# The last stage moved into the experts' block, with accumulating stores

## The chip, the core and the metric

The kernel runs on one core of a Trainium2 chip. A core has five engines that run their own instruction streams and meet through semaphores: TensorE (PE), VectorE (DVE), ScalarE (ACT), GpSimd (POOL) and SyncE (SP, which here only issues transfers), and 16 DMA engines that all queues share. The metric is the device time of one execution in microseconds.

## What is computed

A block with 8 batches of 512 tokens, 256 features: two attention layers and a mixture of 8 experts, each with a layer norm behind it and a residual around it. What matters for the change is the end:

```python
    xs = x.reshape(-1, x.shape[-1])
    gate_logits = xs @ gate_w
    topw, sel = jax.lax.top_k(gate_logits, K)           # K = 2
    topw = jax.nn.softmax(topw)
    comb = (jax.nn.one_hot(sel, E) * topw[..., None]).sum(axis=1)
    out = jnp.zeros_like(xs)
    for i in range(E):                                   # E = 8
        h = jax.nn.silu(xs @ w1[i]) * (xs @ w3[i])
        out = out + comb[:, i:i + 1] * (h @ w2[i])
...
    x = x + _layernorm(_L0_attn_ref(_layernorm(x), ...))
    x = x + _layernorm(_L0_ffn_ref(_layernorm(x), ...))
```

So each token's row of the experts' result is a sum of two experts' rows; it is normalised over its 256 features, and the residual `x` (called `x1` in the kernel) is added.

## The kernel before

The program has three stages, each a block of its own (a program part that all engines enter and leave together).

**attend** runs attention for all batches, written out by hand as a sequence of half steps `HALVES`. Behind each batch's second layer comes its *tail*: the layer norm, the residual (tile `Xres`, stored to the scratch tensor `x1` by SP, line 495), the router, and a rank of each token among the rows of its expert (`tail_6`, lines 1000 to 1026; `base` holds, for each expert, the next free row of its region). POOL scatters each token's row into the scratch tensor `xs`, one region of rows per expert (line 552). At the end DVE works out a table of tiles from the counts (`tile_table`, lines 197 to 258): which expert and which rows each tile of 256 rows has, expert after expert. `ends[e]` is the number of tiles up to and with expert e, `nt[e]` the number of its own. SP meanwhile stores zeros to `ys`, pads to `xs` (line 514) and loads the first weights.

**experts** (from line 1079) is one loop over tiles, three unrolled, on every engine (helper `tiles`). For tile j: SP gathers its 256 rows two tiles ahead (`load_x`, line 1186) and loads the next tile's weights where its expert changes (`load_weights`); PE multiplies in split precision (lines 1256, 1266), ACT takes the high parts of the weights (line 1305) and applies silu (line 1344), DVE multiplies and takes low parts (lines 1406 to 1410); ACT evacuates the result with each row's weight (line 1328, with f = 3 of the next tile, or behind the loop for the last one); POOL adds the rows into the scratch tensor `ys` in DRAM with two indirect DMAs of 128 rows of 1 KB (line 1218), an accumulate, always waiting for the tile before to have landed. Ahead of the tiles SP also loads all of `x1` back into SBUF (line 1192, 4 MB).

**combine** (from line 1419) is the last stage, in a ring of four buffers, over the 8 batches: SP loads a batch of `ys` (512 KB, line 1452), DVE takes batch-norm statistics (lines 1517, 1521), ACT works out the reciprocal deviation with Ln and Exp (lines 1463, 1465), DVE the shift (line 1503), ACT normalises the four 128-row parts (line 1473), DVE adds the residual from SBUF (line 1509), and ACT issues the plain store to `out` (line 1480).

The order of POOL's work in one tile:

```python
            def tile(j, r, s):
                pool.wait_ge(dest_ready, j + 1)
                pool.wait_ge(y_read, j + 1)
                if not (isinstance(j, int) and j == 0):

                    pool.wait_ge(y_out[(s - 1) % UNROLL], STORE * (r + 1 if s else r))
                pool.sem_inc(passed_g, 1)
```

Of the kernel before, what the change touches and what calls it, by code (L numbers as in the profile page):

```python
# [15 lines left out]
F32 = mybir.dt.float32  # L16
# [8 lines left out]
P = 128  # L25
# [171 lines left out]
def tile_table(nc, dve, A, sb, done):  # L197
# [16 lines left out]
    round_f = sb("round_f", [P, 1])  # L214
    steps = Steps(dve, done, 99, 0)
# [36 lines left out]
    did(v.tensor_copy(round_i[:, :], round_f[:, :]))  # L252
    did(v.tensor_scalar(expert_f[:, :], expert_f[:, :], float(E - 1), None, ALU.min))
# [7 lines left out]
def attend(nc, A, dram):  # L261

    with ExitStack() as ctx:
# [151 lines left out]
        def _(sp):  # L415
# [404 lines left out]
        def _(dve):  # L820
# [179 lines left out]
            def tail_6(b):  # L1000
# [15 lines left out]
                v.tensor_copy(Ff[:, :, TOKEN], token2[:, :])  # L1016
                ts.did(v.tensor_copy(Ff[:, :, SECOND], slot_f[:, :, 1]))
# [61 lines left out]
def experts(nc, A, dram):  # L1079


    with ExitStack() as ctx:
# [30 lines left out]
        ys = sb("ysb", [P, UNROLL, MT // P, D])  # L1113

# [10 lines left out]
        dest_v, dest_ready, x1_in = sem("dest_v"), sem("dest_ready"), A["x1_in"]  # L1125
# [3 lines left out]
        passed_g, passed = sem("epassed_g"), sem("epassed")  # L1129
# [35 lines left out]
        def _(sp):  # L1165
# [13 lines left out]
            def load_x(j, r, s):  # L1179
                if not (isinstance(r, int) and r == 0):  # L1180
# [11 lines left out]
            sp.dma_start(A["x1"][:, :, :].rearrange("p (b t) n -> p b (t n)", t=TT),  # L1192
                         dram["x1"].rearrange("(b p t) n -> p b (t n)", p=P, t=TT)).then_inc(x1_in, 16)
# [12 lines left out]
            sp.sem_inc(passed, 1)  # L1206

        @block.gpsimd
        def _(pool):
            def tile(j, r, s):  # L1210
                pool.wait_ge(dest_ready, j + 1)
                pool.wait_ge(y_read, j + 1)
                if not (isinstance(j, int) and j == 0):

                    pool.wait_ge(y_out[(s - 1) % UNROLL], STORE * (r + 1 if s else r))
                pool.sem_inc(passed_g, 1)
                for m in range(MT // P):
# [9 lines left out]
            pool.sem_inc(passed_g, 1)  # L1227
# [67 lines left out]
        def _(act):  # L1295
# [55 lines left out]
            evacuate(j, r, UNROLL - 1)  # L1351

# [65 lines left out]

def combine(nc, A, dram):

    with ExitStack() as ctx:
        def sb(name, shape, dt=F32):
            return ctx.enter_context(nc.sbuf_tensor(name, shape, dt))

        def sem(name):
            return ctx.enter_context(nc.semaphore(name))

        eps_ln, x1 = A["eps_ln"], A["x1"]
        RB = 4
        z = sb("got", [P, RB, TT, D])  # L1430
        res = sb("res", [P, RB, TT, D])
        st = sb("cst", [P, RB, TT, 6])
        mv = sb("cmv", [P, RB, TT, 2])
        lnv = sb("clnv", [P, RB, TT])
        rr = sb("crr", [P, RB, TT])
        shift = sb("shift", [P, RB, TT])

        z_in = [sem(f"z_in{n}") for n in range(RB)]
        out_done = [sem(f"out_done{n}") for n in range(RB)]
        var_ready, ln_done, rstd_ready, shifted, normed, res_ready = (  # L1440
            sem(n) for n in ("cvar_ready", "cln_done", "crstd_ready", "shifted", "normed", "res_ready"))
        chain = sem("cchain")

        block = ctx.enter_context(nc.Block())

        @block.sync
        def _(sp):
            for b in range(B):
                n, r = b % RB, b // RB
                if r > 0:  # L1450
                    sp.wait_ge(normed, b - RB + 1)
                sp.dma_start(z[:, n, :, :].rearrange("p t n -> p (t n)"),
                             dram["ys"][b * S:(b + 1) * S, :].rearrange("(p t) n -> p (t n)", p=P)
                             ).then_inc(z_in[n], 16)

        @block.scalar
        def _(act):
            nc.scalar.preload_act_table_set("natural_log_exp_and_others")

            def rstd(b):  # L1460
                n = b % RB
                act.wait_ge(var_ready, b + 1)
                nc.scalar.activation(lnv[:, n, :], mv[:, n, :, 1], ACT.Ln, bias=eps_ln[:, :]).then_inc(ln_done, 1)  # L1463
                act.wait_ge(ln_done, b + 1)
                nc.scalar.activation(rr[:, n, :], lnv[:, n, :], ACT.Exp, scale=-0.5).then_inc(rstd_ready, 1)  # L1465

            def norm(b):
                n, r = b % RB, b // RB
                act.wait_ge(shifted, b + 1)
                if r > 0:  # L1470
                    act.wait_ge(out_done[n], 16 * r)
                for t in range(TT):
                    last = nc.scalar.activation(res[:, n, t, :], z[:, n, t, :], ACT.Identity,  # L1473
                                                scale=rr[:, n, t:t + 1], bias=shift[:, n, t:t + 1])
                last.then_inc(normed, 1)

            def store(b):
                n = b % RB
                act.wait_ge(res_ready, b + 1)
                act.dma_start(dram["out"][b * S:(b + 1) * S, :].rearrange("(p t) n -> p (t n)", p=P),  # L1480
                              res[:, n, :, :].rearrange("p t n -> p (t n)")).then_inc(out_done[n], 16)

            for b in range(B):
                rstd(b)
                if b > 0:
                    norm(b - 1)
                if b > 1:
                    store(b - 2)
            norm(B - 1)
            store(B - 2)  # L1490
            store(B - 1)
            for n in range(RB):
                act.wait_ge(out_done[n], 16 * (B // RB))

        @block.vector
        def _(dve):
            v = nc.vector
            s = Steps(dve, chain, B, 0)

            def shifts(b):  # L1500
                n = b % RB
                dve.wait_ge(rstd_ready, b + 1)
                v.scalar_tensor_tensor(shift[:, n, :], mv[:, n, :, 0], -1.0, rr[:, n, :], ALU.mult, ALU.mult  # L1503
                                       ).then_inc(shifted, 1)

            def add_x1(b):
                n = b % RB
                dve.wait_ge(normed, b + 1)
                v.tensor_tensor(res[:, n, :, :], res[:, n, :, :], x1[:, b * TT:(b + 1) * TT, :], ALU.add  # L1509
                                ).then_inc(res_ready, 1)  # L1510

            dve.wait_ge(A["x1_in"], 16)
            for b in range(B):
                n, r = b % RB, b // RB
                dve.wait_ge(z_in[n], 16 * (r + 1))  # L1515
                for t in range(TT):
                    last = v.bn_stats(st[:, n, t, :], z[:, n, t, :])  # L1517
                s.did(last)
                s.settle()
                for t in range(TT):  # L1520
                    last = v.bn_aggr(mv[:, n, t, :], st[:, n, t, :])  # L1521
                last.then_inc(var_ready, 1)
                if b > 0:
                    shifts(b - 1)
                if b > 1:
                    add_x1(b - 2)
            shifts(B - 1)
            add_x1(B - 2)
            add_x1(B - 1)


def sandwich(nc, dram, out):

    for name, rows, cols in (("x1", NTOK, D), ("xs", ROWS, XW), ("ys", DUMP + MT, D)):
        dram[name] = nc.dram_tensor(name, [rows, cols], F32, kind="Internal").ap()
    dram["out"] = out
    with ExitStack() as ctx:
        def sb(name, shape, dt=F32):
# [4 lines left out]
             "counts": sb("counts", [P, E]), "own_f": sb("own_f", [P, NT1, MT // P]),   # L1543
             "row_i": sb("row_i", [P, NT1], I32),
# [12 lines left out]

        A["x1"], A["x1_in"] = sb("x1s", [P, B * TT, D]), ctx.enter_context(nc.semaphore("x1_in"))
        experts(nc, A, dram)
        combine(nc, A, dram)  # L1560
# [56 lines left out]
```

## Time and profile before

| | |
|---|---|
| Time, median of 3 runs | 1417.77 us (1416.51 to 1418.86) |
| The profiled execution | 1419.16 us, its span 1417.4 us |
| Busy share of the span | PE 87%, DVE 62%, ACT 42%, POOL 17% |
| DMA | 156.14 MB, mean 110 GB/s |

The span is what lies between the first and the last instruction of the profiled execution; all times of rows are microseconds from its start. PE is busy for 87% of it, but over the last part, where the last stage runs, it does nothing; there the other engines and the DMA queues are to be read.

### The profile page before, as it was taken

Reading aid. Unit: us, or ns where it says so; the run is one execution under the profiler, and the core shown is the slowest. Engines: PE = TensorE matmul, PEld = TensorE weight load, DVE = VectorE, ACT = ScalarE, POOL = GpSimd, SP = SyncE. Lnnn points to the kernel's source line nnn. Section 1 sums busy time; section 2 is a strip of 40 time slices with the busy share of each in tenths; the row PEclk is TensorE's granted clock in tenths of the full one; section 3 lists DMA queues with packets and bytes.
Section 4 is the critical chain, followed back from the end, with each engine's and each line's share of the span. In section 5 each row is a group of like instructions: output and inputs, shape, how many; then the busy total and the mean of one; then the engine's idle time right before and its main releaser. Section 6 shows DMA issues by size and latency. Waiting matters only on the chain. (4 is left out here: it accounts for less than half of the span.)

```text
span 1417.4 us, 30555 instructions
## 1 busy us (share of the span) xinstructions
PE 1240.1 (87%) x9706; PEld 954.4 (67%) x9707; DVE 876.0 (62%) x2495; ACT 591.8 (42%) x1185; POOL 238.4 (17%) x213
## 2 busy tenths in 40 slices
PE   3699999898989999878509999999999999999970
PEld 2345555555545455544309999999999999999960
DVE  5445464757666565765436576676767666657646
ACT  2366656465655556443112242323332324224215
POOL 2000000020203021022220111111111111121220
PEclk9799999999999999999659999999999999999995
DMA  3554546556464555553483331414141414241226
GB/s 81 140 130 118 134 120 149 134 137 155 119 145 124 126 137 147 150 139 101 145 286 116 75 77 30 119 30 119 30 119 30 119 30 119 34 109 35 40 24 237
DMA packets 97484, 156.14 MB, mean 110 GB/s; under 512 B 9456, under 2 KB 73712, under 8 KB 93296
## 3 DMA queue, kind: packets, MB, share of 16 engines
q1 hardware_dynamic: 82800, 132.85, 34.8%
q0 software_dynamic: 13440, 17.97, 7.4%
q10 hardware_dynamic: 1152, 4.19, 0.8%
q8 instruction: 46, 0.75, 0.2%
q14 instruction: 46, 0.38, 0.1%
HBM read 95.82 MB, written 59.16 MB: 109 GB/s over the span
## 5 line engine op out<-in xcount | busy, mean ns | idle before, releaser
L1256 PE MATMUL HB<-hx,hi 128*128 128x256 f32 x1152 | 326.1, 283 | 2.5 <-DVE lx L1375 2.5
L1256 PE MATMUL HB<-lx,hi 128*128 128x256 f32 x1152 | 322.4, 280 | 0.0
L1256 PE MATMUL HB<-hx,lo 128*128 128x256 f32 x1152 | 322.3, 280 | 0.0
L741 ACT ACTIVATE probs<-SC 128x768 f32<-128x768 f32 (+1 forms) x320 | 257.3, 830 | 137.2 <-PE SC L600 135.6
L1344 ACT ACTIVATE gate_s<-HB 128x256 f32<-128x256 f32 x288 | 107.7, 381 | 347.0 <-PE HB L1256 341.6
L596 PE MATMUL SC<-QS,KS 128*128 128x384 f32 (+1 forms) x576 | 210.5, 444 | 15.7 <-DMA QS<-q_stack 9.8
L1256 PEld LDWEIGHTS HB<-hx,hi 128*128 128x128 f32 x1152 | 219.0, 190 | 2.9 <-DVE lo L1361 2.9
L1256 PEld LDWEIGHTS HB<-lx,hi 128*128 128x128 f32 x1152 | 217.4, 189 | 0.0
L1256 PEld LDWEIGHTS HB<-hx,lo 128*128 128x128 f32 x1152 | 217.3, 189 | 0.0
L1406 DVE TENSOR_TENSOR prod<-gate_s,HB 128x256 f32<-128x256 f32 x288 | 120.8, 419 | 155.9 <-ACT gate_s L1344 112.0
L1218 POOL DMA_INDIRECT ys<-ysb,dest_u x72 | 113.9, 1582 | 542.0 <-ACT ysb L1328 515.3
L619 PE MATMUL OP<-probs,VA 128*32 128x192 f32 (+4 forms) x2048 | 162.6, 390 | 18.2 <-ACT probs L741 17.1
L1266 PE MATMUL YB<-hi,hh 128*128 128x256 f32 x576 | 162.4, 282 | 3.5 <-DVE lh L1410 3.0
L1266 PE MATMUL YB<-hi,lh 128*128 128x256 f32 x576 | 160.1, 278 | 0.0
L1266 PE MATMUL YB<-lo,hh 128*128 128x256 f32 x576 | 159.9, 278 | 0.0
L596 PEld LDWEIGHTS SC<-QS,KS 128*128 128x128 f32 x576 | 97.8, 194 | 69.8 <-issue 36.7
L544 POOL TENSOR_TENSOR R<-R,T 128x320 f32<-128x320 f32 x64 | 55.3, 864 | 488.7 <-DVE T L896 488.7
L1410 DVE TENSOR_TENSOR lh<-prod,hh 128x256 fp32r<-128x256 f32 x288 | 122.6, 426 | 9.8
L600 PE MATMUL SC<-mask_b,ident_b 128*128 128x128 bf16 (+3 forms) x576 | 124.0, 288 | 0.0
L1266 PEld LDWEIGHTS YB<-hi,hh 128*128 128x128 f32 x576 | 108.7, 189 | 6.5 <-DVE lh L1410 6.1
L1266 PEld LDWEIGHTS YB<-lo,hh 128*128 128x128 f32 x576 | 108.7, 189 | 0.0
L1266 PEld LDWEIGHTS YB<-hi,lh 128*128 128x128 f32 x576 | 108.1, 188 | 0.0
(157 smaller groups left out, 1565.1 us busy)
## 6 DMA issues: line engine op xcount, KB each, us to landing
QS<-q_stack SPq DMA_DIRECT2D x64, 512.0 KB, 10.0
raw_w<-in_w SPq DMA_DIRECT2D x96, 256.0 KB, 3.4
q_stack<-hl_q SPq DMA_DIRECT2D x64, 256.0 KB
xg<-xs SPq DMA_DIRECT2D x38, 260.0 KB, 2.8
k_stack<-hl_k SPq DMA_DIRECT2D x32, 256.0 KB
KS<-k_stack SPq DMA_DIRECT2D x32, 256.0 KB, 7.5
ys<-pads SPq DMA_DIRECT2D x1, 4352.0 KB, 15.5
Xin<-in_x SPq DMA_DIRECT2D x8, 512.0 KB, 12.7
```

The lines of the kernel that those rows point to most:

```text
L544: nc.gpsimd.tensor_tensor(R[:, t, :], R[:, t, :], T2[:, t % 2, :], ALU.add).then_inc(rot_ready, 1)
L596: mm(out, KS[r][:, g, kt * P:(kt + 1) * P], spread(q, [[S, per], [1, w]]), start=True, stop=False)
L600: last = mm(out, ident_b[:, :], spread(mask_b[l][:, 0:1], [[0, per], [1, mw]]), start=False, stop=True)
L619: last = mm(OP[32 * h:32 * h + 32, kt * P:kt * P + w], VA[k % VRING][:, kt, g, :], probs[:, (CHUNK0[k] + n) % 4, at:at + w], start=(kt == ...
L741: nc.scalar.activation(spread(probs[:, c % 4, 0:1], [[512, nb], [1, cols]]), spread(SC[c % 2][:, 0:1], [[512, nb], [1, cols]]), ACT.Exp, s ...
L1218: nc.gpsimd.indirect_dma_start(dram["ys"], bass.IndirectOffsetOnAxis(ap=dest_u[:, s, m:m + 1], axis=0), ys[:, s, m, :], None, compute_op=A ...
L1256: last = mm(out, w[:, a, c], x[:, s, a, :], start=(a == 0 and p == 0), stop=(a == DH - 1 and p == 2))
L1266: last = mm(YB[s][:, m, :], h[:, k, m * P:(m + 1) * P], w[:, f, :], start=(f == 0 and m == 0 and p == 0), stop=(f == FC - 1 and m == MT // ...
L1344: nc.scalar.activation(gate_s[:, k, :], HB[k][:, 0:MT], ACT.Silu).then_inc(silu_done, 1)
L1406: v.tensor_tensor(prod[:, k, :], gate_s[:, k, :], HB[k][:, MT:2 * MT], ALU.mult).then_inc(gated, 1)
L1410: v.tensor_tensor(lh[:, k, :], prod[:, k, :], hh[:, k, :].bitcast(F32), ALU.subtract).then_inc(h_lo, 1)
```

## The change

The stage combine is gone, and with it the block of its own. Its work goes to the end of the experts' block. In detail:

- The attention stage stores the residual to `out` itself. The scratch tensor `x1`, its load into SBUF and DVE's add of it are gone. The last stores are accumulating DMAs to `out`, which POOL issues, one per batch.
- `tail_6` notes after each batch how many rows of the last expert are in use (`seen`), and `tile_table` turns this into the number of tiles that must have landed for the batch to be complete (`due_i`).
- POOL counts tiles that have landed in the semaphore `landed`; the wait for the tile before comes first in its tile.
- Behind its last tile SP waits, batch by batch, until `landed` has reached the batch's number, and loads the batch. All eight batches have a buffer.
- ACT and DVE go from their last expert tile straight on to the batches. ACT normalises three of the four parts, DVE the fourth, both in place.
- POOL starts on the stores after the last tile has landed.

```diff
@@ tile_table
+    did(v.tensor_scalar(due_n[:, :], A["seen"][:, :], float(MT - 1 - (E - 1) * REG), None, ALU.add))
+    did(v.tensor_scalar(due_n[:, :], due_n[:, :], MT.bit_length() - 1, None, ALU.arith_shift_right))
+    did(v.tensor_copy(due_f[:, :], due_n[:, :]))
+    did(v.tensor_scalar(due_f[:, :], due_f[:, :], ends[:, E - 1:E], nt[:, E - 1:E], ALU.add, ALU.subtract))
+    did(v.tensor_scalar(due_f[:, :], due_f[:, :], 1.0, None, ALU.add))
+    did(v.tensor_copy(A["due_i"][:, :], due_f[:, :]))
@@ attend, SP
-                    sp.dma_start(dram["x1"][tail * S:(tail + 1) * S, :].rearrange("(t p) n -> p t n", p=P),
+                    sp.dma_start(dram["out"][tail * S:(tail + 1) * S, :].rearrange("(t p) n -> p t n", p=P),
                                  Xres[:, :, :]).then_inc(x1_out, 16)
@@ tail_6
+                dve.wait_ge(*freed(key))
+                v.tensor_copy(A["seen"][:, b:b + 1], base[:, E - 1:E])
@@ experts, SP
-            sp.dma_start(A["x1"][:, :, :].rearrange("p (b t) n -> p b (t n)", t=TT),
-                         dram["x1"].rearrange("(b p t) n -> p b (t n)", p=P, t=TT)).then_inc(x1_in, 16)
...
+            for b in range(B):
+
+                due = sp.value_load(A["due_i"][0:1, b:b + 1], min_val=1, max_val=NTILES + 1)
+                sp.wait_ge(landed, due)
+                sp.dma_start(z[:, b, :, :].rearrange("p t n -> p (t n)"),
+                             dram["ys"][b * S:(b + 1) * S, :].rearrange("(p t) n -> p (t n)", p=P)
+                             ).then_inc(z_in[b], 16)
@@ experts, POOL
             def tile(j, r, s):
+                if not (isinstance(j, int) and j == 0):
+
+                    pool.wait_ge(y_out[(s - 1) % UNROLL], STORE * (r + 1 if s else r))
+                pool.sem_inc(landed, 1)
                 pool.wait_ge(dest_ready, j + 1)
                 pool.wait_ge(y_read, j + 1)
-                if not (isinstance(j, int) and j == 0):
-
-                    pool.wait_ge(y_out[(s - 1) % UNROLL], STORE * (r + 1 if s else r))
...
             for s in range(UNROLL):
                 pool.wait_ge(y_out[s], STORE * (r + 1))
-            pool.sem_inc(passed_g, 1)
+            pool.sem_inc(landed, 1)
+            for b in range(B):
+                pool.wait_ge(normed_a, b + 1)
+                pool.wait_ge(normed_v, b + 1)
+                pool.dma_start(dram["out"][b * S:(b + 1) * S, :].rearrange("(p t) n -> p (t n)", p=P),
+                             z[:, b, :, :].rearrange("p t n -> p (t n)"),
+                               accum_op=ALU.add).then_inc(out_done, 16)
+            pool.wait_ge(out_done, 16 * B)
@@ experts, ACT, behind evacuate(j, r, UNROLL - 1)
+            nc.scalar.preload_act_table_set("natural_log_exp_and_others")
...
+            def norm(b):
+                act.wait_ge(shifted, b + 1)
+                for t in range(TT - 1):
+                    last = nc.scalar.activation(z[:, b, t, :], z[:, b, t, :], ACT.Identity,
+                                                scale=rr[:, b, t:t + 1], bias=shift[:, b, t:t + 1])
+                last.then_inc(normed_a, 1)
+
+            for b in range(B):
+                rstd(b)
+                if b > 0:
+                    norm(b - 1)
+            norm(B - 1)
@@ experts, DVE, behind its tiles
+            def scale(b):
+                dve.wait_ge(rstd_ready, b + 1)
+                v.scalar_tensor_tensor(shift[:, b, :], mv[:, b, :, 0], -1.0, rr[:, b, :], ALU.mult, ALU.mult
+                                       ).then_inc(shifted, 1)
+                t = TT - 1
+                v.tensor_scalar(z[:, b, t, :], z[:, b, t, :], mv[:, b, t, 0:1], rr[:, b, t:t + 1],
+                                ALU.subtract, ALU.mult).then_inc(normed_v, 1)
+
             for b in range(B):
+                dve.wait_ge(z_in[b], 16)
                 for t in range(TT):
+                    last = v.bn_stats(st[:, b, t, :], z[:, b, t, :])
+                last.then_inc(chain, 1)
+                dve.wait_ge(chain, b + 1)
                 for t in range(TT):
+                    last = v.bn_aggr(mv[:, b, t, :], st[:, b, t, :])
                 last.then_inc(var_ready, 1)
                 if b > 0:
+                    scale(b - 1)
+            scale(B - 1)
```

## Rows read from the trace of the kernel before

**Rows 1.** The page, chain that ended last: share of the span by line.

```profile
DMA got<-ys 1%; ACT res L1473 1%; DVE cst L1517 0%; DVE res L1509 0%; DVE cmv L1521 0%; ACT clnv L1463 0%; ACT crr L1465 0%; ACTq L1480 0%; DVE shift L1503 0%; DVEq L1515 0%
```

**Rows 2.** The same chain in order of time: start us, us, what.

```profile
1383.07 3.88 DMA got<-ys
...
1413.00 1.23 DVE res L1509
```

**Rows 3.** Timeline, ACT, at the end: start, us, engine line op, idle before.

```profile
1371.95 0.84 ACT L1328 ACTIVATE ysb<-YB,wsel 128x256 f32<-128x256 f32 x2 [3.08 <-PE YB L1266]
1383.08 1.28 ACT L1458 ACT_TABLE_LOAD   x1 [10.30 <-PEq L1082]
...
1390.61 0.30 ACT L1463 ACTIVATE clnv<-cmv,eps_ln 128x4 f32<-128x4 f32 x1 [1.17 <-DVE cmv L1521]
1390.93 0.20 ACT L1465 ACTIVATE crr<-clnv 128x4 f32<-128x4 f32 x1
1391.05 2.06 ACT L1473 ACTIVATE res<-got,shift,crr 128x256 f32<-128x256 f32 x4
```

**Rows 4.** Timeline, DVE, at the end.

```profile
1369.69 0.42 DVE L1410 TENSOR_TENSOR lh<-prod,hh 128x256 fp32r<-128x256 f32 x1
1387.05 1.41 DVE L1517 BATCH_NORM_STATS2 cst<-got 128x6 f32<-128x256 f32 x4 [16.94 <-DMA got<-ys]
1388.49 0.38 DVE L1521 BATCH_NORM_AGGREGATE cmv<-cst 128x2 f32<-128x6 f32 x4
...
1396.01 0.13 DVE L1503 SCALAR_TENSOR_TENSOR shift<-cmv,crr 128x4 f32<-128x4 f32 x1
```

**Rows 5.** Timeline, POOL, the last scatters.

```profile
1361.69 1.55 POOL L1218 DMA_INDIRECT ys<-ysb,dest_u  x1 [13.75 <-ACT ysb L1328]
...
1373.55 1.55 POOL L1218 DMA_INDIRECT ys<-ysb,dest_u  x1 [8.45 <-ACT ysb L1328]
1375.40 1.55 POOL L1218 DMA_INDIRECT ys<-ysb,dest_u  x1 [0.30 <-issue]
```

**Rows 6.** DMA issues by line: queue, op, count, median us to landing.

```profile
ys<-ysb,dest_u POOLq DMA_INDIRECT x72, 3.9
```

**Rows 7.** Waits, 1350 to 1418, all engines: us in total, times, longest.

```profile
ACT L1458 <- PEq L1082: 10.3, 1, 10.3
```

**Rows 8.** Waits of SP's queue, 1300 to 1418.

```profile
SPq L1082 <- PEq L1082: 21.9, 1, 21.9
```

**Rows 9.** Instructions with the tile `hi`: ns min/median/max, first and last start.

```profile
L1305 ACT ACTIVATE hi<-raw_w x96: 612/617/637, 737.7 to 1290.3; 128x512 fp32r<-128x512 f32 x96
```

**Rows 10.** DMA queues, 1383 to 1417: packets, MB, share of 16 engines.

```profile
q1 hardware_dynamic: 1152, 4.19, 36.2%
q10 hardware_dynamic: 1152, 4.19, 31.6%
```

**Rows 11.** DMA queues, 1375 to 1380.

```profile
q0 software_dynamic: 288, 0.26, 46.3%
```

**Rows 12.** Line 968, a normalised subtile on DVE.

```profile
L968 DVE TENSOR_SCALAR Ff<-Xres,mv,rr x32: 404/407/411, 264.2 to 699.4; 128x256 f32<-128x256 f32 x32
```

**Rows 13.** Line 552, the scatters of the attention stage.

```profile
L552 POOL DMA_INDIRECT xs<-Ff,slot_u x64: 954/960/1189, 286.6 to 720.1; - x64
```

**Rows 14.** DMA queues, 1310 to 1344: `ys` scatters (q0), `xg` gathers (q1).

```profile
q0 software_dynamic: 576, 0.52, 13.8%
q1 hardware_dynamic: 605, 0.60, 7.3%
```

**Rows 15.** Windows: us, busy of PE, PEld, DVE, ACT, POOL, PEclk, DMA share, GB/s.

```profile
1375.50:1376.00 0.50, 0.00 (x0) 0.00 (x0) 0.00 (x0) 0.00 (x0) 0.50 (x1) 1.00 0.95 57
1376.00:1376.50 0.50, 0.00 (x0) 0.00 (x0) 0.00 (x0) 0.00 (x0) 0.50 (x1) 0.56 0.89 115
```

**Rows 16.** Timeline of SP's queue between attention and experts.

```profile
723.36 8.74 SPq L514 DMA_DIRECT2D xs<-pads  x8
```

**Rows 17.** Timeline, DVE, last operation of the tile table.

```profile
717.94 0.19 DVE L257 CAST fresh_i<-fresh_f 128x41 int32<-128x41 f32 x1
```

More of the change, by code:

```diff
@@ L214, in tile_table @@
     round_f = sb("round_f", [P, 1])
+    due_f = sb("due_f", [P, B])
+    due_n = sb("due_n", [P, B], I32)
     steps = Steps(dve, done, 99, 0)
@@ L1113, in experts @@
         ys = sb("ysb", [P, UNROLL, MT // P, D])
+        z = sb("got", [P, B, TT, D])
+        st = sb("cst", [P, B, TT, 6])
+        mv = sb("cmv", [P, B, TT, 2])
+        lnv = sb("clnv", [P, B, TT])
+        rr = sb("crr", [P, B, TT])
+        shift = sb("shift", [P, B, TT])
         HB = [pb(f"HB{n}", [P, 2 * MT]) for n in range(RING)]
@@ L1124, in experts @@
         h_psum, silu_done, gated, h_hi, h_lo = (sem("h_psum"), sem("silu_done"), sem("gated"), sem("h_hi"), sem("h_lo"))
-        dest_v, dest_ready, x1_in = sem("dest_v"), sem("dest_ready"), A["x1_in"]
+        dest_v, dest_ready = sem("dest_v"), sem("dest_ready")
         l2_done, y_read = sem("l2_done"), sem("y_read")
         STORE = 16 * MT // P
-        passed_g, passed = sem("epassed_g"), sem("epassed")
+        landed, passed, passed_g = sem("landed"), sem("epassed"), sem("epassed_g")
+        z_in = [sem(f"z_in{b}") for b in range(B)]
+        var_ready, ln_done, rstd_ready, shifted, chain, normed_a, normed_v, out_done = (
+            sem(n) for n in ("cvar_ready", "cln_done", "crstd_ready", "cshifted", "cchain", "normed_a", "normed_v", "out_done"))
         block = ctx.enter_context(nc.Block())
@@ L1351, in _, with rstd @@
             evacuate(j, r, UNROLL - 1)
+            nc.scalar.preload_act_table_set("natural_log_exp_and_others")
+            def rstd(b):
+                act.wait_ge(var_ready, b + 1)
+                nc.scalar.activation(lnv[:, b, :], mv[:, b, :, 1], ACT.Ln, bias=A["eps_ln"][:, :]).then_inc(ln_done, 1)
+                act.wait_ge(ln_done, b + 1)
+                nc.scalar.activation(rr[:, b, :], lnv[:, b, :], ACT.Exp, scale=-0.5).then_inc(rstd_ready, 1)
+            def norm(b):
[9 more added lines that the diff above has]
+            norm(B - 1)
         @block.vector
@@ L1416, in _ @@
             tiles(dve, tile)
[L1419 to L1447, printed above, removed]
-            for b in range(B):
[L1449 to L1471, printed above, removed]
-                for t in range(TT):
[L1473 to L1515, printed above, removed]
-                for t in range(TT):
[L1517 to L1521, printed above, removed]
@@ L1522, in _ @@
                 last.then_inc(var_ready, 1)
                 if b > 0:
[L1524 to L1529, printed above, removed]
+                    scale(b - 1)
+            scale(B - 1)
 def sandwich(nc, dram, out):
-    for name, rows, cols in (("x1", NTOK, D), ("xs", ROWS, XW), ("ys", DUMP + MT, D)):
+    for name, rows, cols in (("xs", ROWS, XW), ("ys", DUMP + MT, D)):
         dram[name] = nc.dram_tensor(name, [rows, cols], F32, kind="Internal").ap()
@@ L1543, in sandwich @@
              "counts": sb("counts", [P, E]), "own_f": sb("own_f", [P, NT1, MT // P]),
+             "seen": sb("seen", [P, B]), "due_i": sb("due_i", [P, B], I32),
              "row_i": sb("row_i", [P, NT1], I32),
@@ L1556, in sandwich @@
         attend(nc, A, dram)
-        A["x1"], A["x1_in"] = sb("x1s", [P, B * TT, D]), ctx.enter_context(nc.semaphore("x1_in"))
         experts(nc, A, dram)
-        combine(nc, A, dram)
 def constants():
```

## The prediction

> **What bounds the kernel now.** I began with the page's chain [rows 1]: it follows back only the last 34 us, all of it work of the last stage (loads of `ys`, batch norm, normalise, add). The same chain in order of time [rows 2] starts with the first `ys` load at 1383.07; that load takes 3.88, eight batches then pass through DVE and ACT until 1414.23, and the last store and the end close the span at 1417.4. So the change acts on the stretch behind the last expert tile, and that stretch has to be followed engine by engine.
>
> The timeline of ACT [rows 3] has the last evacuation of an expert tile end at 1372.79, and the table load of the last stage at 1383.08. DVE [rows 4] has its last expert work end at 1370.11 and then does nothing until 1387.05. POOL [rows 5] issues the last two scatters at 1373.55 and 1375.40, 1.55 each; the second lands some 3.9 later [rows 6], so `ys` is complete at about 1379.3. At the end of the experts' block ACT waits 10.3 [rows 7] and SP 21.9 [rows 8]. SP's next work is the load at 1383.07, so it is free from 1361 at the latest, inside the last tile. Nothing forbids SP to load there. The tail of the kernel before is therefore 1417.4 - 1379.3 = 38.1: hand-over between the blocks 3.8, first load 3.9, eight batches 27.2 (3.4 each), last store and end 3.2.
>
> **When the batches are complete.** There are 72/2 = 36 tiles [rows 6], sorted by expert. The last fresh weights are split near 1290 [rows 9], four tiles of 17 ahead of the end, so expert 7 has tiles 31 to 35. Running the reference's router on its own inputs gives rows 133, 292, 428, 550, 687, 814, 949, 1077 for expert 7 after each batch. With 256 rows a tile, batch 0 needs 1 of its tiles, batches 1 and 2 two, 3 and 4 three, 5 and 6 four, 7 five. POOL reports tile 33 before it scatters tile 34 (1361.69 [rows 5]) and tile 34 ahead of the last one. So five batches can be loaded from 1361 on or a little earlier, two more near 1368 to 1370, and one only at 1379.3.
>
> **The sum, part by part.**
> (a) *Loads moved forward.* Eight plain loads kept the 16 DMA engines busy for 36.2% of 34 us [rows 10], 12.3, so 1.54 per batch. Five take 7.7, in a stretch where the only other traffic is two scatters of tile 34 (1.16 of engine time each, 46.3% of 5 us over two [rows 11]). They cost nothing: they are in by 1370, and the scatter of tile 34 has until 1373.55 to land. Without that cover (a landing 4 later) each us would be on the path.
> (b) *Statistics.* Per batch DVE pays 1.41 + 0.38 and 0.13 for the shift [rows 4], and one normalised subtile at 0.41 [rows 12]; the add of 1.23 [rows 2] is gone. Neighbours overlap a little and one wait comes in: 2.25. ACT pays 0.30 + 0.20 and three of the four parts that take 2.06 [rows 3], 2.1 in all. DVE can start at 1370.1, but its first scaling waits for ACT, whose evacuation and 1.28 table load end at 1374.1. Batches 0 and 1 have their statistics by 1373.7, batch 2 by 1377, then one per 2.25: batch 7 by 1388.2 (its load has landed at 1379.5 + 3.9 = 1383.4), normalised by 1391.8. This is no longer the bound if (c) is right.
> (c) *Stores.* They are now accumulating, all issued by POOL, and POOL waits for the last landing (1379.3) ahead of the first one. By then batches 0 and 1 are normalised, and from there one follows per 2.25. POOL's own issue is bounded by 0.96 (plain scatter [rows 13]) and 1.55 [rows 5], plus 0.3 between two: at most 1.85 a store. The unknown is what the DMA engines need for 512 KB of read, add and write in 4 KB packets. No such row exists. *Lower bound:* a plain store, 31.6% of 34 us over eight [rows 10], 1.34. *Upper bound:* the scatters by bytes, which accumulate in 1 KB packets: 46.3% of 5 us for 0.26 MB [rows 11], 4.6 for 512 KB. *Between:* in one stretch where scatters and gathers run side by side, 0.52 MB of scatters took 13.8% of the engines and 0.60 MB of plain gathers with rows of the same size 7.3% [rows 14]; per byte the accumulate costs 2.2 times the plain transfer. Applied to the plain 4 KB store this gives 2.2 x 1.34 = 2.95. One load and one store, the two passes that an add in memory needs, give 1.54 + 1.34 = 2.88. I take 2.95, as both ways meet there and the packets are those of the plain rows. Eight are 23.6.
> (d) *Path.* Last landing 1379.3; 0.2 to POOL's issue; 2.1 from an issue to its first packets (1373.55 to about 1375.6, where DMA share rises [rows 5, 15]); batch 7's load, which shares the engines, 1.5; the stores 23.6; from the last packets to the end 0.9. End at 1407.6, against 1417.4: 9.8 less. The hand-over between blocks (3.8) and first load (3.9) are inside that.
> (e) *What is added in front.* Six small operations in the tile table, about 0.2 each [rows 17], 1.2: the table is ready at 718.13 [rows 17], and SP reaches its wait on it only after the pad stores that begin at 723.36 and take 8.74 [rows 16], so 12 us cover it. The copy of the count and a wait in `tail_6` are 0.16 and a few hundredths per batch on DVE, 0 to 1.6 in all (POOL has SP's stretch as cover at the last one); I take 0. Removing the 4 MB load of the residual takes transfers away from the first tiles, yet weights and the first two gathers are ahead of it in the queue: 0. It could give a few tenths. `landed` and the reordered wait in POOL's tile: the scatter before has landed 6 us earlier (1361.69 + 1.85 + 3.9 against 1373.55), 0. Storing the residual in the output instead of a scratch tensor is the same transfer, 0. The batch loads stand behind SP's last tile, so nothing is queued behind their waits but later batches. If the early loads are lost, that is the third rival.
>
> The sum is against the profiled execution: 1419.16 - 9.8 = 1409.4. That execution is 1.4 above the median of 1417.77, so the forecast is 1408.
>
> **Rules weighed.** POOL's 0.96 and 1.55 [rows 5, 13] are what an issue takes here, the last two with DVE idle. The Trainium skill, in "SBUF — State Buffer", section "SBUF: two separate sides", warns that a DMA issued from GpSimd cannot get its descriptors written while VectorE runs a two-port operation. By that rule the eight subtiles of 0.41 could hold up POOL for 3.3 in all, which the 1.1 of slack per store absorbs: no change of the sum. No row here shows an issue held up in this way.
>
> A second rule would make another result. Between 1375.5 and 1377, one scatter kept the engines 0.95 and 0.89 busy at 57 and 115 GB/s [rows 15]: much of a short burst's busy time moves nothing. The Trainium skill, in "DMA: Bandwidth & Descriptors", section "Anatomy of one DMA — SWDGE (gpsimd) path", gives a GpSimd DMA as about 2.0 us plus bytes at 436 GB/s. By it a store's data part would be 1.2; as an estimate from that page the stores would never bound and the first rival would hold. The trace speaks against it for 1 KB rows and is silent for 4 KB.
>
> **The rivals.**
> *1. The accumulate is cheap in long packets.* The extra cost seen with 1 KB could be per packet. Then a store is under 2.25, and the end is set by batch 7: 1391.8, POOL's issue 2.1, transfer 1.5, end 0.9: 1396.3 to 1397. POOL's pace gives about the same: eight at 1.85 from 1379.5. That is 20.5 to 21 less: 1397. For: the busy time at 57 GB/s [rows 15]. Against: an add in memory has twice the traffic of a plain store.
> *2. The accumulate costs as much per byte as the scatters.* 8 x 4.6 = 36.8, path 1379.3 + 0.2 + 2.1 + 1.5 + 36.8 + 0.9 = 1420.8, 3.4 more: 1421, slower. Everything gained at the head is given back behind the last landing, since no store can start earlier. The sign turns at (1417.4 - 1384.0)/8 = 4.2 per store. For: the unit may add elements at a fixed rate. Against: the 4.6 holds the start of each short burst, which long queued stores overlap.
> *3. The loads do not run ahead* (the due count comes late, or SP is not free in the last tile). Then eight loads and eight stores share the engines behind 1379.3: 8 x (1.54 + 2.95) = 36, and 1379.3 + 36 + 2.5 = 1418: no change. SP's 21.9 speaks against it.
> *4. POOL's generation of a direct accumulating store is dear*, as where 4 KB rows are cut into four: four times 0.96 plus 0.3 is 4.1 a store, 33 in all, 1379.5 + 33 + 4 = 1416.5: about 1 less.
>
> **How the numbers follow.** Forecast 1408, with its own range of 1403 to 1414 (stores of 2.4 to 3.6): 0.60. Rival 1 (1397): 0.20. Rival 2 (1421): 0.09. Rival 3 (1418): 0.05. Rival 4 (1417): 0.06. A range from 1397 to 1416 leaves out rivals 2 and 3 and half of 4. About 0.2%, 2.8 us, can be told from no change: faster is the forecast, rival 1 and a little of 4, 0.82; within 0.2% rival 3 and most of 4, 0.08; slower 0.10.
>
> **What would show it.** In the new profile: five loads `got<-ys` issued from 1361 or a little earlier, two before 1372, one near 1379.5; DVE's `cst` starting at 1370; no wait on a block end behind the experts; POOL's eight issues from 1379.5 on, at most 1.85 apart unless `normed` holds them; the software queue's share over the last 25 us near 23.6/25, and its packet size 4 KB. The forecast fails if the software queue's time for the 4 MB leaves 19 to 29 us, or if the experts' stretch itself moves.

## The result: an eighth of the tail saved where a fifth was forecast

The changed kernel takes 1415.29 us, median of 20 runs (1410.11 to 1422.52), against 1419.16 for the kernel before in 20 runs made beside them (1415.26 to 1424.35). The ratio is 0.9971, with a 95% interval of 0.9959 to 0.9984: 4.1 us less, 2.3 to 5.8 by the interval. Forecast were 9.8 less. The sign held, and so did the part on early loads; the size was off by more than half, and 1415.29 lies outside the forecast's own range of 1403 to 1414.

The profiled execution took 1416.66, its span 1414.9. The end of the kernel is to be compared from one point that the change doesn't touch: the end of DVE's last expert work. I call what follows it the *tail*. Before it is 1417.4 - 1370.11 = 47.3 [rows 4]. After, DVE's timeline:

```profile
1372.92 0.42 DVE L1462 TENSOR_TENSOR lh<-prod,hh 128x256 fp32r<-128x256 f32 x1
1380.39 1.41 DVE L1481 BATCH_NORM_STATS2 cst<-got 128x6 f32<-128x256 f32 x4 [7.05 <-issue]
1381.84 0.38 DVE L1485 BATCH_NORM_AGGREGATE cmv<-cst 128x2 f32<-128x6 f32 x4
1382.13 1.37 DVE L1481 BATCH_NORM_STATS2 cst<-got 128x6 f32<-128x256 f32 x4
```

The tail is 1414.9 - 1373.34 = 41.6, so 5.7 shorter. The statistics start well ahead of 1387.05 [rows 4], yet 7.05 behind the last expert work, and the profile names no instruction that holds DVE up in between ("issue"). POOL's timeline, the stores:

```profile
1378.68 1.55 POOL L1243 DMA_INDIRECT ys<-ysb,dest_u  x1 [0.30 <-issue]
1386.26 0.92 POOL L1256 DMA_DIRECT2D out<-got  x1 [6.02 <-ACT got L1395]
1388.35 0.86 POOL L1256 DMA_DIRECT2D out<-got  x1 [1.17 <-ACT got L1395]
1390.46 0.84 POOL L1256 DMA_DIRECT2D out<-got  x1 [1.25 <-ACT got L1395]
...
1400.33 0.86 POOL L1256 DMA_DIRECT2D out<-got  x1 [0.63 <-ACT got L1395]
```

The first store is not released by the last landing, which POOL's queue passes at 1382.3, but by ACT, 3.9 later. Windows of the same kernel (us; busy of PE, PEld, DVE, ACT, POOL; PEclk; DMA share; GB/s), and the software queue from 1388 to 1410 and from 1390 to 1408:

```profile
1389.00:1390.00 1.00, 0.00 (x0) 0.00 (x0) 0.96 (x5) 1.00 (x3) 0.21 (x1) 0.50 1.02 205
1408.00:1409.00 1.00, 0.00 (x0) 0.00 (x0) 0.00 (x0) 0.00 (x0) 0.00 (x0) 0.50 0.93 184
1409.00:1410.00 1.00, 0.00 (x0) 0.00 (x0) 0.00 (x0) 0.00 (x0) 0.00 (x0) 0.50 0.18 33
1410.00:1414.90 4.90, 0.00 (x0) 0.00 (x0) 0.00 (x0) 0.00 (x0) 0.00 (x0) 0.50 0.00 0
```

```profile
q0 software_dynamic: 1136, 4.13, 99.1%
q0 software_dynamic: 998, 3.63, 106.5%
```

The engines work without a gap on the accumulating stores. From 1390 to 1408 they move 3.63 MB in 18 us, 2.6 for each 512 KB, and the 205 GB/s of the first row give the same. The eight stores end at 1409.2, if the 0.18 us of work in the third window is packed together; counted back from there, 20.9 for eight, they begin at 1388.3. The eight have 8 x 144 = 1152 packets, and 1136 of them fall into the 22 us of the second fence, at 99.1% of the engines. In the 18 us of its second line the times of the packets add up to 106.5%, so packets of one engine overlap: share times window, which the forecast went by, is more than the time that passes. And then there are 4.9 us in which no engine and no DMA queue does anything. What they are stands in the instructions of the line at which the block ends, before (first fence) and after (second):

```profile
L1082 DVEq DRAIN  x1: 17/17/17, 1374.5 to 1374.5; - x1
L1082 POOLq DRAIN  x1: 3655/3655/3655, 1379.2 to 1379.2; - x1
```

```profile
L1092 SPq DRAIN  x1: 123/123/123, 1382.8 to 1382.8; - x1
L1092 DVEq DRAIN  x1: 524/524/524, 1397.1 to 1397.1; - x1
L1092 ACTq DRAIN  x1: 2746/2746/2746, 1397.3 to 1397.3; - x1
L1092 POOLq DRAIN  x1: 4311/4311/4311, 1410.4 to 1410.4; - x1
```

A drain is the instruction with which an engine leaves a block. POOL's takes 3.66 in the kernel before, and it *is* the hand-over between the blocks. After the change it takes 4.31, and it is the last thing in the span. The waits of SP's queue show the early loads, and where they were held:

```profile
SPq L1092 <- PEq L1092: 31.9, 1, 31.9
SPq L1190 <- DVEq L1418: 15.2, 5, 3.6
SPq L1228 <- POOLq L1238: 5.6, 1, 5.6
SPq L1228 <- POOLq L1252: 5.3, 1, 5.3
```

Exactly two waits for `landed`: one ahead of the sixth batch, one ahead of the eighth, as the table of tiles said. Five loads go one behind the other from 1364.94.

### The profile page after: what moved, and what is told of

Its sections match the earlier page's. It is cut to its first block and busy times, and to the rows that moved or that the text cites. A ratio compares the mean times of both kernels' runs of the same rounds, so it can differ in the third digit from the quotient of the medians.

```text
span 1414.9 us, 30542 instructions
## 1 busy us (share of the span) xinstructions
PE 1235.1 (87%) x9674; PEld 955.9 (68%) x9707; DVE 873.1 (62%) x2509; ACT 588.5 (42%) x1177; POOL 246.1 (17%) x221
```

## Experiments

Eleven kernels were run. Each gets its ratio to the kernel before, and its tail, which is free of the 3 us by which the attention stage differs from one execution to the next. Line numbers are those of the changed kernel, moved by a line or two where an edit adds some.

**The changed kernel once more.**

> The changed kernel once more, as the base for the runs beside it. Theory: about 4 us (0.3%) under the kernel before, with the same tail: DVE's statistics start about 7 after its last expert work, eight stores paced 2.1 apart, last packets near 5 ahead of the end, and POOL's drain of 4.3 as the last thing in the span. Rival: the 7 on DVE, or the 4.3 of the drain, belong to that one execution; then they are gone or under half here.

Ratio 0.9976 (0.9961 to 0.9992). DVE waits 6.45, POOL's drain is again 4.31, the tail 1410.3 - 1369.43 = 40.9. Both idle stretches belong to the kernel, not to one execution.

**The last wait on SP.**

```diff
@@ experts, SP
+            sp.wait_ge(out_done, 16 * B)
@@ experts, POOL
-            pool.wait_ge(out_done, 16 * B)
```

> Only the wait for the last stores moves from POOL to SP. Theory: POOL's drain is a cost of its own of some 4 us that began only when POOL's wait was over; here it begins when the last store is issued, 9 ahead of the landing, and is hidden: 4 less than the changed kernel (ratio to before about 0.994). Rival A: the drain waits until the software queue's transfers have landed and adds its 4 behind them wherever it begins: no change. Rival B: the drain waits for the landing but adds nothing: also 4 less, with a drain of 9 or more instead of 4.

```profile
L1092 POOLq DRAIN  x1: 13804/13804/13804, 1396.9 to 1396.9; - x1
L1092 SPq DRAIN  x1: 7/7/7, 1407.5 to 1407.5; - x1
```

The drain begins when the last store is issued and lasts 13.8, until 1410.7. SP has seen the last landing by 1407.5, so the drain ends 3.2 behind it. The theory that its cost could be hidden under its own stores falls; rival A is nearly right: the drain waits for what POOL's queue has in flight and ends 3.2 behind it. From that landing to the end of the span it is 3.4, against 4.7 where POOL waits first. Tail 40.4, ratio 0.9957 (0.9939 to 0.9975), whose interval overlaps that of the changed kernel.

**All loads behind the last landing.**

```diff
@@ experts, SP
-                due = sp.value_load(A["due_i"][0:1, b:b + 1], min_val=1, max_val=NTILES + 1)
+                due = sp.value_load(A["due_i"][0:1, B - 1:B], min_val=1, max_val=NTILES + 1)
```

> All eight loads wait for the last tile's landing, so that the engines are free of them while DVE leaves its loop. Theory on DVE's late start: the 5.5 us in which DVE waits for nothing shown is the fetch of its next instructions, which stands behind the batch loads; without these it falls to the 2.8 of the kernel before. Rival: it belongs to the new code and stays at 5.5. In either case DVE's first statistics come at the last landing plus the first load (3.9), some 6 later than with early loads, loads and stores share the engines, and the kernel is 5 to 8 slower than the changed one, about 0.1 to 0.3% above the kernel before.

These are DVE's control instructions at the end of its loop, here (first fence) and in the second run of the changed kernel (second):

```profile
L1160 DVEq ALU_OP  x2: 40/40/40, 1373.4 to 1377.6; - x2
L1160 DVEq COMPARE_BRANCH  x2: 50/53/56, 1373.5 to 1377.7; - x2
L1160 DVEq FUSED_REGOPS  x1: 74/74/74, 1376.6 to 1376.6; - x1
```

```profile
L1160 DVEq ALU_OP  x2: 40/40/40, 1369.0 to 1375.1; - x2
L1160 DVEq COMPARE_BRANCH  x2: 50/53/56, 1369.1 to 1375.2; - x2
L1160 DVEq FUSED_REGOPS  x1: 74/74/74, 1374.0 to 1374.0; - x1
```

From the branch that leaves the loop to the next instruction: 1376.6 - 1373.5 = 3.1 without batch loads, 4.9 with them. The extra 2 come from the loads. The rest, 3 of gap and 1.8 of register loads (`live_i`, `round_i`), is there on DVE in every kernel; ACT, POOL and SP leave the same loop in 0.2 to 0.3.

The records do show what moves in the gap: a packet of the instruction queue. It falls between 1374.7 and 1375.2 here (first fence), 1.3 behind the branch, and between 1376.6 and 1377.1 in the first run of the changed kernel (second), 3.6 behind the branch at 1373.0:

```profile
q14 instruction: 1, 0.01, 3.8%
```

```profile
q1 hardware_dynamic: 36, 0.14, 82.1%
q14 instruction: 1, 0.01, 3.9%
```

It is so in all thirteen traces: DVE's next instruction starts 1.8 behind the start of such a packet (2.2 in the run with five plain batches), and that packet comes 1.0 to 1.3 behind the branch in the five kernels where at most a rest of the batch loads is moving, and 2.7 to 3.6 behind it in the eight with five early loads. So the time that the loads add is time in which the packet has not started. No row says which engine the packet serves; that DVE waits for it rests on this agreement.

The tail is 49.1, 8.2 longer than with early loads, and 1.8 longer than before; the ratio is 1.0001 (0.9988 to 1.0014). So the early loads are worth 8, which is all of the gain and more.

**Plain stores from POOL.**

```diff
@@ experts, POOL
-                             z[:, b, :, :].rearrange("p t n -> p (t n)"),
-                               accum_op=ALU.add).then_inc(out_done, 16)
+                             z[:, b, :, :].rearrange("p t n -> p (t n)")).then_inc(out_done, 16)
```

> The eight stores of POOL without the add, so the residual is missing from the output; all else as in the changed kernel. Theory: an accumulating store keeps the 16 DMA engines busy 2.6, a plain one 1.3, so with plain ones the pace of ACT and DVE (2.1) decides and the last packets end some 3 behind the last issue: the end is 4 to 6 earlier than in the changed kernel. Rival: POOL's descriptor writing paces the stores; then they end as before, within 1.

Queue of POOL's stores, 1382 to 1398 here (first fence), and 1383 to 1406 in the second run of the changed kernel (second):

```profile
q0 software_dynamic: 1152, 4.19, 64.7%
```

```profile
q0 software_dynamic: 1152, 4.19, 99.0%
```

The times of the same 1152 packets add up to 0.647 x 16 = 10.4 plain and 0.990 x 23 = 22.8 accumulating: 1.29 and 2.85 per store, 2.2 times as much. As the accumulating packets overlap, one such store passes in 2.6 in the steady queue. How fast a full queue of plain stores would pass isn't seen here, as ACT and DVE set the pace. The last landing comes 3.0 behind the last issue instead of 9.8, the tail is 1402.6 - 1368.35 = 34.3, the ratio 0.9904 (0.9879 to 0.9928). POOL's descriptor writing is no bound: its issues keep the 2.1 of ACT and DVE.

**Plain stores from SP.**

```diff
@@ experts, SP
+            for b in range(B):
+                sp.wait_ge(normed_a, b + 1)
+                sp.wait_ge(normed_v, b + 1)
+                sp.dma_start(dram["out"][b * S:(b + 1) * S, :].rearrange("(p t) n -> p (t n)", p=P),
+                             z[:, b, :, :].rearrange("p t n -> p (t n)")).then_inc(out_done, 16)
+            sp.wait_ge(out_done, 16 * B)
@@ experts, POOL: its stores and the wait for them are gone
```

> Plain stores again (the residual is missing from the output), but issued by SP, so that POOL issues nothing behind its last scatter. Theory: POOL's drain lasts until some 3.3 to 4.3 behind the last landing of what POOL itself issued. It then stands right behind the scatters, as in the kernel before, and is hidden; the end comes 1 behind the last store's landing instead of 4.7: 3 to 4 less than with plain stores from POOL. Rival: the drain takes its time at the block's end in any case, or stores from SP land later; then the same time as those.

```profile
L1092 POOLq DRAIN  x1: 3655/3655/3655, 1383.5 to 1383.5; - x1
L1092 DVEq DRAIN  x1: 524/524/524, 1396.2 to 1396.2; - x1
L1092 ACTq DRAIN  x1: 2744/2744/2744, 1396.4 to 1396.4; - x1
L1092 SPq DRAIN  x1: 7/7/7, 1401.9 to 1401.9; - x1
```

POOL's drain is back at the 3.66 of the kernel before, right behind the last scatter, and hidden. SP drains in 0.007 at 1401.9 and the span ends at 1402.1. Tail 29.7, 4.6 less than with the same stores from POOL; ratio 0.9877 (0.9858 to 0.9897). The last landing comes 29 to 30 behind DVE's last expert work in both, so nearly all of the 4.6 is the drain. In this block it costs only where POOL's own transfers are the last ones.

**Three batches early, the rest when DVE has arrived.**

```diff
@@ experts, SP
             for b in range(B):
-
+                if b == 3:
+                    sp.wait_ge(arrived, 1)
@@ experts, DVE
             tiles(dve, tile)
+            dve.sem_inc(arrived, 1)
```

> The changed kernel, but SP loads only three batches ahead; from the fourth on it waits until DVE has left its loop. Theory: the DMA engines are then free when DVE fetches its next code; its gap without a shown reason is about 3 and not 4.6 to 5.5, the first statistics come 4.7 behind its last expert work and not 6.5 to 7, the first store 1.5 to 2 earlier, and so does the end (0.1% less than the changed kernel). Rival: the gap is that of the scatter's traffic or of the code and stays; then no change, or up to 1 more from later loads.

```profile
1373.02 1.41 DVE L1484 BATCH_NORM_STATS2 cst<-got 128x6 f32<-128x256 f32 x4 [4.36 <-issue]
```

DVE is there 4.36 behind its last expert work, and its gap is 2.76. That half held. The end did not come earlier: tail 41.8, ratio 0.9979 (0.9964 to 0.9994). The five later loads now meet the last two scatters, whose landing took 5.0 and 6.8 behind their issue (first fence) and not 3.8 and 4.4 (second, the changed kernel again):

```profile
DMA to landing us min/median/max: 5.0/5.9/6.8
```

```profile
DMA to landing us min/median/max: 3.8/4.1/4.4
```

The first store, now held by the landing, is issued at 1381.6, 12.9 behind the last expert work, against 12.9 and 12.3 in the two runs of the changed kernel.

**The attention side alone, in the kernel before.** The copy of the count with its wait, and the six operations of the tile table, as in the diff of the change; `experts` and `combine` as before.

> The kernel before with the change's additions to the attention stage alone: the copy of the count with its wait in each tail, and six operations in the tile table; their results are used by nobody. Theory: hidden, 0 (within 0.1%). Rival: the changed kernel's tail is 5.8 to 6.4 shorter while its median is 3.4 to 4 lower, so about 2 may be lost ahead of it; if these operations are it, the ratio is about 1.001 to 1.002.

Ratio 0.9999 (0.9985 to 1.0012), tail 47.2. Nothing measurable; more than 1.7 us is excluded.

**The accumulating stores alone, in the kernel before.**

```diff
@@ attend, SP: stores the residual to out; experts, SP: no load of x1
@@ combine, ACT: no stores; DVE: no add
+        @block.gpsimd
+        def _(pool):
+            for b in range(B):
+                n = b % RB
+                pool.wait_ge(normed, b + 1)
+                pool.dma_start(dram["out"][b * S:(b + 1) * S, :].rearrange("(p t) n -> p (t n)", p=P),
+                               res[:, n, :, :].rearrange("p t n -> p (t n)"), accum_op=ALU.add
+                               ).then_inc(out_done[n], 16)
```

> The other part alone: the kernel before with its last stage where it was, but with the residual in the output and POOL's accumulating stores in place of DVE's add. Theory: stores begin near 1395, share the engines with the last four loads, 8 x 2.6 + 4 x 1.5 = 27, and the landing and POOL's drain come behind them (5): the end is near 1427, 9 later, ratio 1.006 to 1.007. Rival: the removed add frees DVE and loads hide between stores; then the end is near 1417 and the ratio 1.000 to 1.002.

```profile
1402.07 0.85 POOL L1486 DMA_DIRECT2D out<-res  x1 [2.43 <-ACT res L1471]
1410.08 0.84 POOL L1486 DMA_DIRECT2D out<-res  x1 [7.16 <-ACT res L1471]
```

Ratio 1.0056 (1.0038 to 1.0074), tail 1427.3 - 1371.25 = 56.1: 8.8 longer. Loads and stores share the DMA engines, as the theory had it: the 7.16 ahead of the fifth store go back to the load of the sixth batch, for which DVE waits 6.14 (first line below). That load lands some 9 behind its issue, the two after it 10.7 and 11.2, against 3.9 for the first load in the kernel before. The theory also had POOL's drain behind the last landing here. It is nearly gone (second line):

```profile
1405.43 1.40 DVE L1507 BATCH_NORM_STATS2 cst<-got 128x6 f32<-128x256 f32 x4 [6.14 <-DMA got<-ys]
L1419 POOLq DRAIN  x1: 696/696/696, 1426.3 to 1426.3; - x1
```

POOL's stores are the last transfers here as well, but they have a block of their own, and the 3.66 were paid at the end of the experts' block, in the gap ahead of the last stage. So the long drain goes with the block that holds the 72 scatters, and not with POOL's transfers being last as such: 3.66 with the scatters alone, 0.70 with the eight stores alone, 4.31 with both. What in that block sets the 3.66 stays open.

**The moved stage without accumulating stores.** DVE adds the residual of the last `KB` batches from SBUF, ACT normalises all four parts of these, SP stores them plain and does all last waits; `KB` is 8 here.

```diff
@@ experts, SP
             load_x(1, 0, 1)
+            sp.dma_start(x1s[:, :, :].rearrange("p (b t) n -> p b (t n)", t=TT),
+                         dram["out"][(B - KB) * S:, :].rearrange("(b p t) n -> p b (t n)", p=P, t=TT)).then_inc(x1_in, 16)
...
+            for b in range(B - KB, B):
+                sp.wait_ge(added, b - (B - KB) + 1)
+                sp.dma_start(dram["out"][b * S:(b + 1) * S, :].rearrange("(p t) n -> p (t n)", p=P),
+                             z[:, b, :, :].rearrange("p t n -> p (t n)")).then_inc(out_plain, 16)
@@ experts, POOL
-            for b in range(B):
+            for b in range(B - KB):
@@ experts, DVE, add_x1(b - 2) behind scale(b - 1)
+                v.tensor_tensor(z[:, b, :, :], z[:, b, :, :], x1s[:, n * TT:(n + 1) * TT, :], ALU.add
+                                ).then_inc(added, 1)
```

> The moved stage without any accumulating store: the residual (4 MB) is loaded ahead of the tiles, DVE adds it for all eight batches, SP stores them plain, POOL's drain stands behind the last scatter. If moving and early loading are the gain and the accumulating stores a loss, this beats the changed kernel: DVE's work is 8 x (1.77 + 1.16) = 23.5 from 6.45 behind its last expert work, 2 for the last batch, 3.7 for the last store: 35.7 from there to the end instead of 41 (47.3 in the kernel before), ratio about 0.992. Rival: the add on DVE was the bound of the last stage before, and eight of them cost what the accumulating stores cost: 41, ratio 0.996 to 0.998.

Tail 1405.6 - 1369.63 = 36.0 (35.7 was expected), ratio 0.9908 (0.9889 to 0.9927): 5 less tail than the changed kernel, with the residual's 4 MB load back and DVE's eight adds in place. The last landing is reached 35.6 behind DVE's last expert work, against 36.1 in the second run of the changed kernel: eight adds on DVE take about as long as eight accumulating stores. What is gained lies behind the landing, where POOL's drain is gone (0.3 to the end instead of 4.7).

**Three plain batches at the end** (`KB` = 3).

> A version meant to beat both: POOL accumulates batches 0 to 4 only. For the last three DVE adds the residual from SBUF (1.5 MB loaded ahead of the tiles), ACT normalises all four parts, and SP issues plain stores. SP also does the last waits. Theory: accumulates end after 5 x 2.6 = 13 and POOL's drain 3.4 behind them is covered by the rest; DVE's and ACT's work ends 3.5 later than in the changed kernel and the last plain store lands 3.2 behind it: from DVE's last expert work to the end 33 to 35 instead of 41, 6 to 8 less (ratio to before 0.992 to 0.993). Rival: the plain stores queue up behind the accumulates on the same engines and land as late as these would have; then 2 to 3 less.

```profile
1394.54 1.23 DVE L1495 TENSOR_TENSOR got<-got,x1s 128x1024 f32<-128x1024 f32 x1 [0.74 <-ACT got L1405]
1396.93 1.23 DVE L1495 TENSOR_TENSOR got<-got,x1s 128x1024 f32<-128x1024 f32 x1 [1.09 <-ACT got L1405]
1398.89 1.22 DVE L1495 TENSOR_TENSOR got<-got,x1s 128x1024 f32<-128x1024 f32 x1 [0.74 <-ACT got L1405]
```

```profile
L1092 POOLq DRAIN  x1: 11129/11129/11129, 1392.2 to 1392.2; - x1
L1092 SPq DRAIN  x1: 7/7/7, 1404.0 to 1404.0; - x1
```

Tail 1404.3 - 1371.55 = 32.8, ratio 0.9911 (0.9890 to 0.9932). POOL's drain ends at 1403.3 and is just covered. By its tail it is the shortest with the full result; its median of 1405.21 and the 1407.79 with eight plain ones have ratios that can't be told apart. Both beat the two kernels of this study.

**Five plain batches** (`KB` = 5).

> As the version with three plain batches at the end, with five: three accumulates only. Theory: DVE's two more adds (0.8 each net of the subtile) move the last store by 1.7, the accumulates have long landed: 33 to 34.5 from DVE's last expert work to the end, 0 to 1.7 more than with three plain ones. Rival: with three it is the sharing of the DMA engines with the accumulates that delays the last stores; then five are 1 less.

Tail 1407.4 - 1372.51 = 34.9, ratio 0.9933 (0.9910 to 0.9955): 2.1 more tail than with three. DVE began 7.88 behind its last expert work here, against 6.39 in the run with three, 1.5 later, so the number of batches explains only about half a us of it.

## Why the forecast was off, step by step

The forecast for the path behind the last landing was 0.2 + 2.1 + 1.5 + 23.6 + 0.9 = 28.3. In the profiled execution it took 1414.9 - 1382.3 = 32.6. Term by term:

- **Last landing to first store: 0.2 forecast, 3.9 measured.** The step that failed is in (b), "DVE can start at 1370.1". It started 7.05 later. Of that, 4.4 stood in the trace of the kernel before: DVE's drain is at 1374.5 there, 4.4 behind 1370.11, and I took the whole stretch up to 1387.05 for a wait. The end of the loop has its price on DVE (2.7 to 3.1 of gap and 1.8 of register loads), and nobody pays it while the engine would wait anyway. The other 2.6 (2.0 in the second run) come from the early loads, which (a) put at nothing, "They cost nothing". The runs with late loads and with three early ones both bring the gap back to about 3. In every trace the gap ends 1.8 to 2.2 behind the start of a packet of the instruction queue, which starts later where the batch loads fill the DMA engines; that DVE waits for it is an inference from that agreement.
- **Issue to first packets: 2.1 forecast,** about 2 measured, up to the 1388.3 counted back above; the engines are full from 1389.
- **Batch 7's load: 1.5 forecast, 0 measured.** As the stores began later, the load was done before them.
- **Eight stores: 23.6 forecast, 20.9 measured,** 2.6 each against 2.95. The ratio of 2.2 held: the packets' times add up to 2.85 a store, against 2.95 forecast and 1.29 for a plain one. What was wrong is to take this sum for time that passes, since accumulating packets overlap. *Rival 1* (a cheap accumulate) and *rival 2* (4.6 by bytes) are both excluded.
- **Last packets to the end: 0.9 forecast, 5.7 measured** (5.0 from the very last packet, which ends at 1409.9). This is the largest miss. In (d) I took the end over from the kernel before, where ACT issued the last stores, and wrote that "The hand-over between blocks (3.8)" is gained. The hand-over was POOL's drain at the end of the block with the scatters. With the last stage inside that block and POOL's transfers last, it moved to the end and grew from 3.66 to 4.31; with the block boundary kept, the same stores are followed by a drain of 0.70. The row of 3.66 was there to be read. The run with stores from SP shows that it goes away for 4.6 in the tail.

Together +3.7, 0, -1.5, -2.7 and +4.8: 4.3 more path, which takes the forecast 9.8 down to 5.5; the tail is 5.7 shorter. The medians say 4.1 less, with 2.3 to 5.8 as interval; the two agree, and the run of the attention side alone leaves no more than 1.7 for the steps ahead of the tail.

The other steps: the count of batches per tile was right to the batch. Their times were not: (a) had the five early loads in by 1370, at the end of DVE's last expert work, and they were in some 3 behind it. The scatter of tile 34, beside them, landed 8.7 behind its issue instead of 3.9, and so the sixth and seventh loads went 2.0 and 3.0 behind DVE's last expert work. Both were covered: POOL's next scatter waited for ACT until 1.5 behind that landing. The pace of ACT and DVE was 2.10 against 2.25, and isn't the bound. *Rival 3* (loads not ahead) didn't occur; run on purpose, it gave a ratio of 1.0001, as the "no change" that it was priced at. *Rival 4*: POOL's issue of a direct accumulating store is 0.84 to 0.94, below both bounds. The front costs nothing, as (e) had it.

On the two rules weighed: POOL's first five issues lie beside DVE at full work and take 0.84 to 0.92, and the last two, behind DVE's end, take 0.84 and 0.86. So the lock between VectorE and GpSimd of which the Trainium skill warns ("SBUF — State Buffer", section "SBUF: two separate sides") shows no trace here; whether DVE's operations in this stretch are two-port ones no row tells. Plain stores from POOL landed 2.9 to 3.0 behind their issue. The rule of the Trainium skill ("DMA: Bandwidth & Descriptors", section "Anatomy of one DMA — SWDGE (gpsimd) path"), 2.0 and bytes at 436 GB/s, gives an estimate of 3.2 for them: it agrees for the plain ones; the accumulating ones move 205 GB/s.

Where the gain lies: early loading is worth 8.2 of tail (late loads against the changed kernel). The accumulating stores, chosen to take an add of 1.23 off DVE, cost more than they save in either place: 8.8 in the kernel before, where they hold up the loads on the shared DMA engines, and 5 in the new one, nearly all of it the drain of POOL, which issues them. No run has them issued by another engine, or in a block of their own behind early loads.

## What to carry to other kernels

When the last work moves into another block or to another engine, the end of that engine's block moves with it: look at what its last wait and its drain take, also where they now hide in a gap between stages, and let an engine with a cheap end issue the last transfers. A stretch in which an engine waits hides what it does at a loop's end; to forecast an earlier start, find in the trace when it was ready, not when its last instruction ended. An accumulating store buys a saved add with twice the packet time: here eight of them took as long as the adds where nothing else used the DMA engines, and 8.8 longer where they shared them with the loads. And the sum of packet times is not the time that passes, as packets can overlap.

## What the runs showed of the hardware

- POOL's drain took 3.66 at the end of a block with 72 indirect scatters whose landing had been waited for, 4.31 where eight direct stores, plain or accumulating, followed them in the same block, and 0.70 in a block with eight direct accumulating stores alone. Begun with stores in flight it lasted 13.8, 11.1 and 9.6, and ended 3.5 to 3.6 behind their last packet. SP's drain took 0.007 to 0.12, in the same kernels.
- An accumulating store of 512 KB in 4 KB packets passes in 2.6 in a steady queue; its packets' times add up to 2.85 on 16 engines, those of a plain one to 1.3.
- At the end of the experts' loop DVE stood still for 2.7 to 3.1 with no or few batch loads moving, and for 4.6 to 5.7 while five loads of 512 KB filled the DMA queues. In every trace it went on 1.8 to 2.2 behind the start of a packet of the instruction queue. ACT, POOL and SP left the same loop in 0.2 to 0.3.
